# An attention and expert layer on one core: the value bias as a row, low halves on another engine, one transfer for the negated maxima, and a new order of the steps

## The diff under test

The attention output used to get the value bias per channel, on ACT for the high half (oh) and on DVE for the low half (ol). Now the bias goes through the output weights once, at the start, by two small matmuls, and is added to the output bias row (bo_bc) that is stored in rows_d. The store of these rows comes later, at slot 1 of the first iteration. The low half is a plain subtraction on POOL. The two transfers of the negated maxima of a group are one, with a stride over the partitions. The tables and the banks are new.

```diff
 PE_AT = {
-    1: [(0, "out", 1, -2)],
-    2: [(0, "ta", 1, 1), (0, "mt", 1, 0), (2, "pv", 3, -1)],
-    3: [(2, "qk", 0, 1), (2, "qk", 1, 1)],
-    4: [(0, "t2", 0, -2), (1, "t2", 1, -2), (3, "v", 0, 1)],
-    5: [],
-    6: [(0, "gate", 0, -2), (3, "mt", 2, 0)],
+    1: [(0, "out", 1, -2), (3, "mt", 1, 0)],
+    2: [(0, "ta", 1, 1), (2, "pv", 3, -1)],
+    3: [],
+    4: [(0, "qk", 0, 1), (0, "qk", 1, 1), (1, "t2", 0, -2)],
+    5: [(1, "t2", 1, -2), (1, "v", 0, 1)],
+    6: [(0, "mt", 2, 0), (2, "gate", 0, -2)],
     7: [(0, "pv", 0, 0), (3, "qk", 2, 1), (3, "moe", 0, -2)],
-    8: [],
-    9: [(0, "mt", 3, 0), (0, "qk", 3, 1), (3, "moe", 1, -2)],
-    10: [(3, "pv", 1, 0)],
-    11: [(3, "moe", 2, -2)],
-    12: [(3, "v", 1, 1)],
-    13: [(3, "moe", 3, -2), (3, "mt", 0, 1)],
-    14: [],
+    8: [(3, "mt", 3, 0)],
+    9: [(0, "qk", 3, 1), (3, "moe", 1, -2)],
+    10: [],
+    11: [(0, "pv", 1, 0), (3, "moe", 2, -2)],
+    12: [],
+    13: [(0, "moe", 3, -2)],
+    14: [(0, "v", 1, 1), (0, "mt", 0, 1)],
 ACT_AT = {
-    1: [(0, "hf_a", 0, 1), (0, "hh_a", 0, 1), (2, "negm", 1, 0), (3, "hf_a", 1, 1)],
-    2: [(0, "hh_a", 1, 1), (2, "ou", 3, -1)],
-    3: [(1, "qk_hi", 0, 1), (2, "qk_hi", 1, 1), (3, "hf_c", 0, -2), (3, "hh_c", 0, -2)],
-    4: [(0, "hf_c", 1, -2), (0, "hh_c", 1, -2)],
-    6: [(0, "vst", 0, 1), (0, "negm", 2, 0)],
-    13: [(0, "oh", 0, -1), (0, "vst", 1, 1), (3, "negm", 0, 1), (3, "oh", 1, -1)],
+    0: [(2, "hf_a", 0, 1)],
+    1: [(0, "hh_a", 0, 1), (2, "negm", 1, 0), (2, "hf_a", 1, 1)],
+    2: [(1, "hh_a", 1, 1), (2, "ou", 3, -1)],
+    4: [(0, "qk_hi", 0, 1), (0, "qk_hi", 1, 1), (1, "hf_c", 0, -2), (1, "hh_c", 0, -2), (2, "hf_c", 1, -2),
+        (3, "hh_c", 1, -2)],
+    5: [(2, "negm", 2, 0)],
+    6: [(0, "vst", 0, 1), (1, "gate_exp", 0, -2)],
+    9: [(0, "qk_hi", 3, 1), (3, "oh", 0, -1), (3, "z0", 1, -2)],
+    10: [(1, "oh", 1, -1)],
...
 DVE_AT = {
-    1: [(2, "bn_c", 0, -2), (2, "bn_c", 1, -2), (2, "bn_c", 2, -2), (2, "bn_c", 3, -2)],
-    3: [(1, "qk_lo", 0, 1), (2, "qk_lo", 1, 1)],
-    7: [(0, "bn_a", 0, 2), (2, "bn_a", 1, 2), (3, "rmax", 3, 0), (3, "qk_lo", 2, 1), (3, "zs", 0, -2),
-        (3, "bn_a", 2, 2)],
-    8: [(3, "bn_a", 3, 2)],
-    14: [(0, "ol", 0, -1), (3, "ol", 1, -1)],
-    15: [(0, "zs", 3, -2), (3, "ot", 0, -1), (3, "rmax", 1, 1)],
+    0: [(0, "rmax", 1, 0), (0, "ot", 0, -2), (3, "bn_c", 0, -2), (3, "ot", 1, -2)],
+    1: [(3, "bn_c", 1, -2)],
+    2: [(1, "bn_c", 2, -2), (1, "bn_c", 3, -2), (2, "ag_c", 0, -2)],
+    4: [(0, "qk_lo", 0, 1), (1, "qk_lo", 1, 1), (1, "invert", 0, -1)],
+    7: [(3, "bn_a", 0, 2), (3, "bn_a", 1, 2), (3, "rmax", 3, 0)],
+    8: [(0, "qk_lo", 2, 1), (0, "zs", 0, -2)],
+    10: [(0, "qk_lo", 3, 1), (1, "bn_a", 2, 2), (2, "zs", 1, -2), (2, "bn_a", 3, 2)],
...
 POOL_AT = {
     0: [(0, "hl_a", 0, 2), (0, "hl_a", 1, 2), (0, "norm_c", 0, -1), (0, "xg", 0, 0), (0, "hl_c", 0, -1),
-        (0, "hl_c", 1, -1), (0, "spread", 3, 1), (0, "om", 0, 0), (0, "om", 1, 0), (0, "finish", 0, -1)],
-    1: [(0, "norm_a", 0, 3), (0, "spread", 0, 2), (0, "finish", 1, -1), (0, "x1", 0, 0)],
-    2: [(0, "spread", 1, 2)],
-    3: [(0, "x1", 1, 0)],
-    5: [(0, "spread", 2, 2)],
+        (0, "spread", 3, 1), (0, "hl_c", 1, -1), (0, "om", 0, 0), (0, "om", 1, 0), (0, "ol", 0, 0), (0, "ol", 1, 0),
+        (0, "finish", 0, -1), (0, "norm_a", 0, 3)],
+    1: [(0, "finish", 1, -1), (0, "x1", 0, 0), (0, "x1", 1, 0), (0, "spread", 0, 2), (0, "spread", 1, 2)],
+    6: [(0, "spread", 2, 2)],
 SP_AT = {
     0: [(0, "store_qk", 0, 2), (0, "store_qk", 1, 2), (0, "load_a", 0, 3), (0, "load_stack", 0, 2),
-        (0, "load_aug", 2, 1), (0, "load_stack", 1, 2), (0, "store_ou", 0, 1), (0, "store_qk", 2, 2),
-        (0, "load_aug", 3, 1), (0, "load_rz", 0, 0), (0, "store_qk", 3, 2)],
+        (0, "load_aug", 2, 1), (0, "load_rz", 0, 0), (0, "load_aug", 3, 1), (0, "load_stack", 1, 2),
+        (0, "store_ou", 0, 1), (0, "store_qk", 3, 2), (0, "store_qk", 2, 2)],
...
             def load_aug(b, g):
                 wait(sp, "nm_ready", b * 4 + g + 1)
-                for j in range(2):
-                    at = HALF * j + MX_ROWS
-                    sp.dma_start(qs[at:at + 1, 2 * g:2 * g + 2, :].rearrange("o a (t q) -> o (a t) q", t=QT),
-                                 negm[8 * j:8 * j + 8, :]).then_inc(s["aug_loaded"], 16)
+                sp.dma_start(qs[MX_ROWS::HALF, 2 * g:2 * g + 2, :].rearrange("j a (t q) -> j (a t) q", t=QT),
+                             negm[:]).then_inc(s["aug_loaded"], 16)
...
             def experts():
+                for c in range(DC):
+                    x_ = mm(ps[0:NB, ST + 2, 0:D], bv_rep[:, c, :], wo_f[:, c, :], start=(c == 0), stop=(c == DC - 1))
                 x_.then_inc(s["set_pe"], 1)
...
-                nc.scalar.activation(oh[:, c, :], om[:, c, :], ACT.Identity, bias=bv[:, c:c + 1]).then_inc(s["oh_ready"], 1)
+                nc.scalar.activation(oh[:, c, :], om[:, c, :], ACT.Copy).then_inc(s["oh_ready"], 1)
...
-            def o_lo(b, c):
-                wait(dve, "oh_ready", b * 2 + c + 1)
-                wait(dve, "out_ready", b * 2)
-                v.scalar_tensor_tensor(ol[:, c, :], om[:, c, :], bv[:, c:c + 1], oh[:, c, :], ALU.add,
-                                       ALU.subtract).then_inc(s["ol_ready"], 1)
...
+                step(v.tensor_tensor(bo_bc, ps[0:NB, ST + 2, 0:D], bo_bc, ALU.add))
+                step(v.tensor_tensor(mrow[:, D:2 * D], g_abs[:, 0:D], bo_bc, ALU.mult))
...
+            def o_lo(b, c):
+                wait(pool, "oh_ready", b * 2 + c + 1)
+                wait(pool, "out_ready", b * 2)
+                q.tensor_tensor(ol[:, c, :], om[:, c, :], oh[:, c, :], ALU.subtract).then_inc(s["ol_ready"], 1)
```

More of the change, by code:

```diff
@@ L45 @@
 BANK = {("ta", 0): 1, ("ta", 1): 0, ("mt", 1): 1, ("qk", 0): 1, ("qk", 1): 0, ("t2", 0): 1, ("t2", 1): 0,
-        ("mt", 2): 1, ("v", 0): 1, ("gate", 0): 0, ("qk", 2): 0, ("moe", 0): 1, ("mt", 3): 0, ("qk", 3): 1,
-        ("moe", 1): 0, ("moe", 2): 1, ("moe", 3): 1, ("mt", 0): 0, ("v", 1): 0, ("out", 0): 0, ("out", 1): 0,
-        ("pv", 0): 0, ("pv", 1): 1, ("pv", 2): 0, ("pv", 3): 1}
+        ("mt", 2): 0, ("v", 0): 1, ("gate", 0): 0, ("qk", 2): 0, ("moe", 0): 1, ("mt", 3): 0, ("qk", 3): 1,
@@ L49 @@
+        ("moe", 1): 0, ("moe", 2): 0, ("moe", 3): 1, ("mt", 0): 1, ("v", 1): 0, ("out", 0): 0, ("out", 1): 0,
+        ("pv", 0): 1, ("pv", 1): 1, ("pv", 2): 0, ("pv", 3): 1}
 ACT_AT = {
-    1: [(0, "hf_a", 0, 1), (0, "hh_a", 0, 1), (2, "negm", 1, 0), (3, "hf_a", 1, 1)],
-    2: [(0, "hh_a", 1, 1), (2, "ou", 3, -1)],
-    3: [(1, "qk_hi", 0, 1), (2, "qk_hi", 1, 1), (3, "hf_c", 0, -2), (3, "hh_c", 0, -2)],
-    4: [(0, "hf_c", 1, -2), (0, "hh_c", 1, -2)],
-    6: [(0, "vst", 0, 1), (0, "negm", 2, 0)],
@@ L55 @@
[L55 to L59, removed]
-    13: [(0, "oh", 0, -1), (0, "vst", 1, 1), (3, "negm", 0, 1), (3, "oh", 1, -1)],
-    15: [(0, "z0", 3, -2), (0, "ou", 2, 0)],
+    0: [(2, "hf_a", 0, 1)],
[3 more added lines that the diff above has]
+        (3, "hh_c", 1, -2)],
@@ L62 @@
+    5: [(2, "negm", 2, 0)],
+    6: [(0, "vst", 0, 1), (1, "gate_exp", 0, -2)],
+    7: [(0, "ou", 0, 0), (1, "qk_hi", 2, 1), (2, "z0", 0, -2)],
+    8: [(3, "negm", 3, 0)],
+    9: [(0, "qk_hi", 3, 1), (3, "oh", 0, -1), (3, "z0", 1, -2)],
+    10: [(1, "oh", 1, -1)],
+    11: [(2, "ou", 1, 0)],
+    12: [(2, "z0", 2, -2)],
+    13: [(0, "z0", 3, -2)],
+    14: [(0, "vst", 1, 1), (2, "negm", 0, 1), (3, "ou", 2, 0)],
 }
 DVE_AT = {
-    0: [(3, "ot", 1, -2)],
-    1: [(2, "bn_c", 0, -2), (2, "bn_c", 1, -2), (2, "bn_c", 2, -2), (2, "bn_c", 3, -2)],
@@ L66 @@
-    2: [(2, "ag_c", 0, -2)],
-    3: [(1, "qk_lo", 0, 1), (2, "qk_lo", 1, 1)],
-    4: [(1, "invert", 0, -1), (1, "rmax", 2, 0)],
-    6: [(0, "gate_max", 0, -2), (3, "gate_rest", 0, -2)],
-    7: [(0, "bn_a", 0, 2), (2, "bn_a", 1, 2), (3, "rmax", 3, 0), (3, "qk_lo", 2, 1), (3, "zs", 0, -2),
-        (3, "bn_a", 2, 2)],
-    8: [(3, "bn_a", 3, 2)],
-    10: [(0, "qk_lo", 3, 1), (3, "zs", 1, -2)],
-    12: [(0, "zs", 2, -2), (3, "rmax", 0, 1)],
-    13: [(0, "ag_a", 0, 2)],
-    14: [(0, "ol", 0, -1), (3, "ol", 1, -1)],
@@ L77 @@
-    15: [(0, "zs", 3, -2), (3, "ot", 0, -1), (3, "rmax", 1, 1)],
+    0: [(0, "rmax", 1, 0), (0, "ot", 0, -2), (3, "bn_c", 0, -2), (3, "ot", 1, -2)],
+    1: [(3, "bn_c", 1, -2)],
+    2: [(1, "bn_c", 2, -2), (1, "bn_c", 3, -2), (2, "ag_c", 0, -2)],
+    4: [(0, "qk_lo", 0, 1), (1, "qk_lo", 1, 1), (1, "invert", 0, -1)],
+    5: [(0, "rmax", 2, 0)],
+    6: [(1, "gate_max", 0, -2), (3, "gate_rest", 0, -2)],
+    7: [(3, "bn_a", 0, 2), (3, "bn_a", 1, 2), (3, "rmax", 3, 0)],
+    8: [(0, "qk_lo", 2, 1), (0, "zs", 0, -2)],
@@ L78 @@
+    10: [(0, "qk_lo", 3, 1), (1, "bn_a", 2, 2), (2, "zs", 1, -2), (2, "bn_a", 3, 2)],
+    11: [(0, "ag_a", 0, 2)],
+    12: [(3, "zs", 2, -2)],
+    13: [(1, "zs", 3, -2), (1, "rmax", 0, 1)],
 }
@@ L88 @@
```

(52 more changed lines are left out.)

## The program it belongs to

```python
mod = (silu(c) @ wmod).reshape(B, 6, 1, -1)
sa, ca, ga, sb, cb, gb = (mod[:, j] for j in range(6))
ga, gb = (sign(g) * maximum(abs(g), 0.25) for g in (ga, gb))
h = layernorm(x) * (1 + ca) + sa
q, k, v = split(h @ w_qkv.T + b_qkv)
scores = q @ k.T / sqrt(16) + alibi_causal_mask          # per head
attn = softmax(scores) @ v
x = x + ga * (attn @ w_out.T + b_out)
h = layernorm(x) * (1 + cb) + sb
p = softmax(h @ gate_W.T)                                # 8 experts
cnt = sum((p > 0.3).astype(int)[:, :, None] == arange(8), axis=1)
out = einsum(h, expert_W, cnt * p) @ out_W.T
return x + gb * out
```

## The kernel as it stood

| what | value |
|---|---|
| time, median of 3 runs | 1619.7 us |
| the profiled execution's own time | 1623.59 us |
| its span in the profile | 1621.6 us |
| PE busy | 1480.8 us (91%) |
| PEld busy | 943.5 us (58%) |
| DVE busy | 1281.8 us (79%) |
| ACT busy | 1160.5 us (72%) |
| POOL busy | 809.4 us (50%) |
| mean granted clock of TensorE | 0.971 of full speed |

### One profiled run, no edit

One profiled execution on the slowest core, in us unless ns is written; L12 is line 12 of the kernel. 1 busy time (PEld: TensorE's weight loads), 2 busy tenths in 40 slices (PEclk: granted clock), 3 DMA queues, 4 the chain that ended last, 5 costly groups with the idle time before them and its releaser, 6 DMA issues.

```text
span 1621.6 us, 56230 instructions
## 1 busy us (share of the span) xinstructions
PE 1480.8 (91%) x21456; PEld 943.5 (58%) x21456; DVE 1281.8 (79%) x3074; ACT 1160.5 (72%) x2466; POOL 809.4 (50%) x871
## 2 busy tenths in 40 slices
PE   5788999999999999999999999999999999999874
PEld 4455566656656566566556666655565665666542
DVE  4577788888888888888878888887878887888732
ACT  0277777877777778777777877777777777787651
POOL 1112446664554566545455664545466444456445
PEclk8799999999999999999999999999999999999887
DMA  3245555545545545455554545555544455554430
GB/s 114 92 132 161 151 165 154 159 137 163 171 150 180 166 146 161 135 163 159 167 166 150 164 146 152 174 154 172 152 144 145 156 167 151 166 165 139 139 90 30
DMA packets 198737, 241.07 MB, mean 149 GB/s; under 512 B 24030, under 2 KB 148902, under 8 KB 198470
## 3 DMA queue, kind: packets, MB, share of 16 engines
q1 hardware_dynamic: 198476, 237.48, 48.3%
HBM read 135.06 MB, written 101.81 MB: 146 GB/s over the span
## 4 chain that ended last, share of the span: by engine, by line
PE 53%; issue 12%; DVE 10%; DMA 10%; SPq 7%; POOL 6%; ACT 2%; POOLq 0%; DVEq 0%; ACTq 0%
PE ps L508 19%; PE ps L607 9%; PE ps L659 7%; PE ps L602 6%; PE ps L654 5%; DMA xa<-in_L_attn_x 4%; DVE mxp L881 4%; DMA qk_d<-qk_st 3%; DVE qk_st L813 3%; PE ps L622 2%; SPq L364 2%; PE ps L524 2%; DVE zr L893 2%; DMA qs<-negm 1%; SPq L366 1%
## 5 line engine op out<-in xcount | busy, mean ns | idle before, releaser
L881 DVE TENSOR_REDUCE mxp<-ps 128x4 f32<-128x512 f32 (+1 forms) x1536 | 832.1, 592 | 108.9 <-PE ps L622 106.0
L688 ACT ACTIVATE prob<-ps 128x512 f32<-128x512 f32 (+1 forms) x1536 | 703.1, 524 | 94.0 <-PE ps L607 86.5
L622 PE MATMUL ps<-kz,qs 49*128 49x128 f16 (+1 forms) x4096 | 407.5, 232 | 0.0
L607 PE MATMUL ps<-qs,kz 50*128 50x128 f16 (+2 forms) x3584 | 402.1, 241 | 3.3 <-DVE mxp L881 1.6
L1021 POOL TENSOR_TENSOR om<-oc,rz 128x512 f32<-128x512 f32 x64 | 80.0, 1271 | 569.4 <-issue 543.2
L607 PEld LDWEIGHTS ps<-qs,kz 50*128 50x128 f16 x3584 | 263.7, 95 | 87.2 <-issue 24.5
L622 PEld LDWEIGHTS ps<-kz,qs 49*128 49x128 f16 x4096 | 287.7, 95 | 3.4 <-DVE mxp L881 1.3
L602 PE MATMUL ps<-mk 64*128 64x256 bf16 x1024 | 200.6, 276 | 59.2 <-DMA qs<-negm 36.7
L659 PE MATMUL ps<-prob,va 128*32 128x384 f32 (+2 forms) x3072 | 236.7, 380 | 0.0
L654 PE MATMUL ps<-prob,va 128*32 128x128 f32 x4096 | 209.0, 276 | 0.6 <-DVE qk_st L813 0.6
L618 PE MATMUL ps<-mk 64*128 64x256 bf16 x1024 | 201.8, 278 | 7.3 <-DMA kz<-qk_d 5.1
(11 more groups left out here) (119 smaller groups left out, 2813.8 us busy)
## 6 DMA issues: line engine op xcount, KB each, us to landing
qk_d<-qk_st SPq DMA_DIRECT2D x128, 256.0 KB, 3.0
ou_d<-ou SPq DMA_DIRECT2D x128, 256.0 KB, 2.3
qs<-qk_d SPq DMA_DIRECT2D x256, 96.0 KB, 2.4
kz<-qk_d SPq DMA_DIRECT2D x256, 96.0 KB, 2.4
xa<-in_L_attn_x SPq DMA_DIRECT2D x32, 512.0 KB, 5.0
qk_d<-qk_st SPq DMA_DIRECT2D x128, 128.0 KB, 3.3
xc<-in_L_attn_x SPq DMA_DIRECT2D x32, 512.0 KB, 4.8
oc<-ou_d SPq DMA_DIRECT2D x32, 512.0 KB, 5.0
```

Of the source, the lines that this page charges most:

```text
L607: x_ = mm(bank[:, col:col + w * P], kz[rows, h // 2, kt * P:(kt + 1) * P], qs[rows, h // 2, qt * P:(qt + w) * P], start=(n > 0), stop=(n > ...
L622: x_ = mm(bank[:, col * P:(col + w) * P], qs[rows, h // 2, qt * P:(qt + 1) * P], kz[rows, h // 2, kt * P:(kt + w) * P], start=(n > 0), sto ...
L688: nc.scalar.activation(prob[:, h % 8, at:at + w], ps[:, ST + n, 0:w], ACT.Exp, scale=1.0 / FS).then_inc(s["exp_done"], 1)
L881: v.tensor_reduce(mxp[:, g % 2, at, first:first + apart * (BLOCKS[n] - 1) + 1:apart], bank.rearrange("p (m k) -> p m k", k=P), AX.X, ALU.m ...
```

## A guess before measuring

TensorE, busy 1480.8 us, was taken to set the time. Terms of 20 + 10 + 10 - 15 = 25 us off gave 1595 us, between 1563 and 1628, with chances 0.70 faster, 0.08 same, 0.22 slower.

## On the chip

The kernel after takes 1602.32 us (median; 1599.05 to 1605.4 us) against 1620.75 us for the kernel before beside it: about 18 us less. The profiled execution after took 1599.05 us, the fastest of the four, with a span of 1597.0 us and a mean granted clock of 0.975; the clock of the other three was 0.971 to 0.973.

A forecast was written before the change was run, and what follows sets the result against it.

The forecast's parts named there:

- The place: TensorE from 838 to 848 us: a stall of 1.8 us, then about 1.7 us lost at the lower clock.
- The second issue of the negated maxima: In-order queue, group 2: one transfer for two saves some 0.65 us per batch, 20 of 36.7 us over 32 batches.
- The statistics of the next input and the clock: DVE's statistics, waiting 37.0 us for input, move later; fewer stalls return some clock: together 10 us off.
- The clock: TensorE's granted clock, 0.72 after the stall: fewer stalls return some, within the 10 us shared with DVE's statistics.
- The late transpose: Moving group 2's transpose three places forward helps little, since the queue is what is late.
- The second norm's transposes: TensorE waits 22.6 us for POOL; these transposes come one chunk later, saving 10 us.
- New waits: 15 us added: five ACT evictions gather early in slot 4, and stores of q and k come no sooner.
- The low halves and the bias: Low halves cost DVE 58.1 us, POOL about 74 us; off the steady path, so move and bias row count nothing.
- The other side: POOL delivers some 0.7 us later per iteration, the queue slips, new waits outweigh 25 us: near 1636 us; slower 0.22.

The follow-up runs named there:

- the fastest kernel found: Kernel before with one transfer for the negated maxima, next input's statistics at slot 10, and stores of q and k first: 1573.65 us, ratio 0.9692.

## Afterwards

### Why the prediction was right

The kernel became 18 us faster by the medians, 21 us by the ratio (1.3%), where 25 us were forecast: 1602.32 us for 1595 us. The place was right, the terms were sized wrongly in both directions, and one argument was false; that the errors nearly cancel is luck.

**The main cause.** At slot 8 TensorE's scores and maxima met in-order lists that were late: the queue with the stacked rows and the negated maxima, and DVE, blocked by statistics of an input that had not landed. The change shortened both. Put back alone in the kernel after, the early statistics cost 24 us (the time is that of the kernel before again, ratio 1.0023) and the second transfer 15 us. Added alone to the old tables, one transfer gave 10 us and the late statistics 16 us more, ratio 0.984: as much as the whole change with its 0.9872. So these two are enough for the gain. The costs of undoing them do not add up to the gain; that each one left brings the same stall back fits this, but no run undid both.

**The second issue of the negated maxima, put at 20 us.** Alone in the kernel before it gave 10 us. The mechanism was right, the size was off: the wait for these maxima fell from 36.7 to 9.6 us, but TensorE then waited 13.5 us for the stacked rows issued just ahead and 13.7 us for DVE's maxima, and DVE's wait for the next input rose from 37.0 to 49.5 us. The iteration that the prediction read shows it already. The weight load waited for the transfer and the matmul for DVE's maxima, to the same moment, and DVE had first stood 2.09 us for the input (timeline before):

```profile
838.38 0.43 DVE L792 BATCH_NORM_STATS2 st_a<-xa 128x6 f32<-128x256 f32 x1 [2.09 <-DMA xa<-in_L_attn_x]
840.02 0.09 PEld L602 LDWEIGHTS ps<-mk 64*128 64x128 bf16 x1 [1.66 <-DMA qs<-negm]
840.03 0.28 PE L602 MATMUL ps<-mk 64*128 64x256 bf16 x1 [1.17 <-DVE mxp L881]
```

A wait that is named after the last of several late things is not worth its full length.

**The statistics of the next input and the clock, together put at 10 us.** This was far too small: moving these statistics gave 16 us beside one transfer in the kernel before, and moving them back cost 24 us in the kernel after. The prediction gave DVE's 37.0 us no price of their own; the statistics stand in front of the maxima that TensorE needs.

**The clock.** The prediction read a stall followed by a granted clock of 0.72, a stretch partly at 1.2 and partly at 2.4 GHz, and expected fewer stalls to give some of it back. That held in the two traces: of 198 stretches of 6 us between 200 and 1400 us, 7 had a clock below 0.90 before and 1 after, and the sum of (1 less the clock) times 6 us fell from 8.4 to 1.7 us, while TensorE's busy time fell from 1480.8 to 1476.2 us. So 5 to 7 us of the 24.6 us between these traces are clock, not waiting. The trace after is of the fastest of four executions, so it may show the clock's share too large.

**The late transpose, put at next to nothing.** This step was false. The prediction argued that moving the transpose of group 2's maxima forward helps little where the queue is what is late. The queue did run later than the transpose, but with the transpose late again, and the next step on TensorE in the other PSUM bank, the kernel took 10 us more, and 19 us where that step shared its bank. In the traces the loss is not a longer wait: with that step in the other bank, TensorE's idle time was 120.7 us against 120.8 us in the kernel after, its busy time 1488.2 us against 1476.2 us, at a clock of 0.969 against 0.975. The transpose had split one wait of 0.67 us at slot 6 into 0.17 and 0.21 us. That this is what kept the clock up is argued from the trace, not shown; and in the old tables, with the stores of q and k first, one transfer and late statistics, the late place did no such harm (no stretch below 0.90).

**The second norm's transposes, put at 10 us.** Oversized. Two thirds of the 22.6 us of waiting were near the start and the end of the span; between 200 and 1450 us they were 7.4 us. They went to zero there, but the fastest kernel found has 7.3 us of them still.

**New waits, put at 15 us.** The prediction expected them from ACT's evictions gathered in slot 4 and from stores of q and k that come no sooner. Between 200 and 1450 us the second came: 10.3 us more of waiting for the stacked rows (1.1 to 11.4 us). The first hardly did: ahead of slot 8 the waits for ACT went from 9.1 to 10.4 us (5.7 for the exponentials, 4.7 for the high halves). Not foreseen were 8.7 us more for DVE's maxima at slot 2 (1.0 to 9.7 us) and 7.3 us for ACT's exponentials at the start of slot 8. Together that is about 28 us, nearly twice the term, though 17.6 us of it stand at slot 8, where the wait for the negated maxima went. Why DVE's maxima are later is open: putting the second norm's statistics back in one place left that wait at 10.5 us of the span, against 11.0 us.

**The low halves and the bias, put at nothing.** Right: with both as before, the time was 0.9869 of the kernel before's, against 0.9872 for the kernel after. DVE's 58 us of work were off the path, and POOL had room for 73.7 us.

**The other side, 1636 us, if POOL's longer list pushed the queue back,** did not come: TensorE waited for POOL's second norm 3 times in all and never between 200 and 1450 us, and it waited 1.5 us for the negated maxima, which the queue issued behind the stacked rows as before.

What the change left is the queue's order. The stores of q and k stand behind a store that waits for DVE's reciprocal; issuing them first took the kernel after to a ratio of 0.9742, and the kernel before, with that, one transfer and the late statistics, to 0.9692 (1573.65 us). That is below the new tables with the stores first: what else the new tables moved did not help.

### What to carry to other kernels

Where several in-order lists meet at one point, the wait that the profile names is only the one that came last: look for what stands next behind it (here a 37 us wait on another engine) before pricing its removal, and expect the pieces not to add up. When a kernel gets slower, compare TensorE's idle and busy time apart: a loss of 10 us here was all busy time at a lower clock, while 27 us of idle time on ACT added nothing to TensorE's idle time. In an in-order list, put a step that waits for a slow transfer behind the steps that the bottleneck engine needs, and a store whose data are ready ahead of one that still waits; reordering a queue gave more here than moving 58 us of work between engines. Read waits of a steady window, not of the whole span, when they are to be multiplied by iterations.

### What the runs showed of the hardware

A small DVE instruction became four times as long in the kernel after: the one that adds epsilon to four variances (ve_c) took 170 ns before and 667 ns after, on the same 128 x 4 numbers. The timeline after shows POOL's subtraction of the low halves over it, from 1039.71 to 1041.99 us, and the DVE instruction ending at 1042.02 us, first DVE, then POOL:

```profile
1041.30 0.72 DVE L810 TENSOR_SCALAR ve_c<-mv_c 128x4 f32<-128x4 f32 x1
```

```profile
1039.71 2.28 POOL L1005 TENSOR_TENSOR hl_a<-hf_a,hh_a 128x512 f16<-128x512 f32 x2
```

In the fastest kernel, with the old tables, it is 170 ns again. The Trainium skill, page SBUF — State Buffer, section SBUF: two separate sides, says that a VectorE instruction in a 2-port mode or with two SBUF inputs and a GpSimd instruction hold a shared pair of ports as an exclusive lock, which the later one waits out for the whole instruction. The trace agrees as far as it goes: the DVE instruction ends 0.03 us after POOL's, as in 29 of its 32 instances; the three others, with no instruction of POOL beside them, took 170 ns, as all 32 did before. In which mode the DVE instruction ran, no run here shows. On the path of TensorE it stands right ahead of the late maxima at slot 2, yet with ve_c at 374 ns, after the second norm's statistics were put back, that wait and the time were the same; the kernel after with ve_c at 170 ns was not run.
